# Taking the lifted scores one step later on VectorE, at the head of its step

### Which function is being tuned?

```python
# x: (8, 1024, 64), adj: (8, 1024, 1024), about 8 nonzero entries in a row, H = 8 heads of D = 64
h = jnp.maximum(_layernorm(x, axis=-1), 0.0)
x = x + _L0_gnn_ref(h, adj, Wq, bq, Wk, bk, Wv, bv, edge_bias, Wp, bp)

def _L0_gnn_ref(atom_embeddings, edges, Wq, bq, Wk, bk, Wv, bv, edge_bias, Wp, bp):
    q = (atom_embeddings @ Wq + bq).reshape(b, m, h, d)
    k = (atom_embeddings @ Wk + bk).reshape(b, m, h, d)
    v = (atom_embeddings @ Wv + bv).reshape(b, m, h, d)
    scores = jnp.einsum('bmhd,bnhd->bhmn', q, k) * scale
    scores = scores + jnp.transpose(edge_bias[edges], (0, 3, 1, 2))
    scores = jax.nn.leaky_relu(scores, NEG_SLOPE)
    mask = (edges > 0)[:, None, :, :]
    scores = jnp.where(mask, scores, -1000000000.0)
    attn = jax.nn.softmax(scores, axis=-1)
    out = jnp.einsum('bhmn,bnhd->bmhd', attn, v).reshape(b, m, h * d)
    return out @ Wp + bp
```

### What does the change do?

`take_scores(p, u)` moves from step `p` to step `p+1` of VectorE's loop, and from behind `mark`, `count_used` and `take_ranks` to a place right behind `invert` and `norm`, ahead of `copy_o`. GpSimd's `line` moves from one step behind the scores to two. No other lag changes; the instructions and their sizes stay the same.

```diff
-        KEYS_16, NATURAL, LINE, TURN, PV, NORM, TURN_O, PROJECT = -3, 1, 1, 3, 4, 5, 6, 7
+        KEYS_16, NATURAL, TAKE, LINE, TURN, PV, NORM, TURN_O, PROJECT = -3, 1, 1, 2, 3, 4, 5, 6, 7
...
                 if p is not None:
                     invert(p)
                     norm(p)
+                p = pair(s, TAKE)
+                if p is not None:
+                    for u in range(2):
+                        take_scores(p, u)
                 p = pair(s, TURN_O)
                 if p is not None:
                     copy_o(p)
...
                 if t is not None:
                     take_ranks(t)
-                p = pair(s)
-                if p is not None:
-                    for u in range(2):
-                        take_scores(p, u)
                 p = pair(s, NATURAL)
                 if p is not None:
                     copy_natural(p)
```

### What did one profiled run look like?

The page is one execution under the profiler, slowest core; times in us unless marked ns, Lnnn a source line. Parts: engine busy times, 40 slices in busy tenths (PEclk is TensorE's granted clock), DMA queues, the critical chain, the costliest instruction groups (busy, mean ns, idle before and its releaser), DMA issues.

```text
span 141.2 us, 4565 instructions; the slowest of 8 cores (139.5 to 141.2 us)
## 1 busy us (share of the span) xinstructions
PE 123.6 (88%) x1626; PEld 102.6 (73%) x1626; DVE 101.1 (72%) x420; ACT 96.5 (68%) x224; POOL 84.7 (60%) x159
## 2 busy tenths in 40 slices
PE   6998978889879999979599899897999989999930
PEld 2366746679769889968499789786888889877530
DVE  2697998896877879884924889786767779656610
ACT  3285989897957898879707887899179798344000
POOL 6941318899965889997823889794633654420000
PEclk9999999999999999999959999999999999999997
DMA  5799995074071004400801000000000000000001
GB/s 97 83 142 141 200 140 127 7 133 173 0 116 37 5 2 73 80 0 5 149 0 23 0 7 2 0 5 2 5 19 0 7 0 5 0 19 5 0 7 28
DMA packets 3229, 6.50 MB, mean 46 GB/s; under 512 B 1282, under 2 KB 1538, under 8 KB 3202
## 3 DMA queue, kind: packets, MB, share of 16 engines
q0 software_dynamic: 1296, 4.19, 20.1%
q1 hardware_dynamic: 1906, 1.97, 5.6%
HBM read 9.57 MB, written 0.79 MB: 73 GB/s over the span
## 4 chain that ended last, share of the span: by engine, by line
PE 43%; DVE 24%; issue 13%; ACT 12%; DMA 2%; SPq 0%; DVEq 0%; ACTq 0%
PE bank L1153 10%; PE bank L1172 6%; ACT q_full L1344 5%; PE bank L1135 5%; PE bank L1076 4%; DVE w L1510 4%; ACT steep L1323 3%; PE bank L1160 3%; DVE onehot L1473 2%; DMA x_rows<-x_by_tile 2%; DVE nat_sb L1526 2%; DVE t L1518 2%; PE bank L1111 2%; PE bank L1109 2%; PE bank L1112 2%
## 5 line engine op out<-in xcount | busy, mean ns | idle before, releaser
L893 POOL TENSOR_SCALAR w<-w,top_neg 128x256 f32<-128x256 f32 x64 | 33.8, 537 | 23.5 <-DVE top_neg L1510 23.3
L1510 DVE CUSTOM_DVE_ANT_0 w<-bank,steep 128x256 f32<-128x256 f32 x64 | 24.6, 421 | 16.8 <-issue 12.6
L1323 ACT ACTIVATE steep<-bank,beta 128x256 f32<-128x256 f32 x64 | 27.1, 483 | 4.8 <-PE bank L1112 3.9
L1307 ACT ACTIVATE t_sb<-bank 128x512 fp32r<-128x512 f32 x32 | 19.1, 606 | 10.7 <-PE bank L1046 7.1
L1111 PE MATMUL bank<-t_sb,q_hi 128*128 128x256 f32 x64 | 23.3, 365 | 0.0
L1153 PE MATMUL bank<-nat_sb,pt 128*64 128x65 f32 x512 | 22.4, 230 | 0.6 <-DVE o_norm L1547 0.5
L1351 ACT ACTIVATE pt<-bank 128x512 f32<-128x512 f32 x32 | 19.6, 613 | 2.8 <-PE bank L1135 2.8
L1135 PE MATMUL bank<-ident,w 128*128 128x128 f32 x128 | 19.7, 276 | 0.9 <-ACT pt L1351 0.9
L1153 PEld LDWEIGHTS bank<-nat_sb,pt 128*64 128x64 f32 x512 | 18.1, 140 | 2.9 <-issue 1.5
L916 POOL TENSOR_TENSOR q_lo<-q_full,q_hi 128x256 fp32r<-128x256 f32 x24 | 18.2, 757 | 2.0
L1112 PE MATMUL bank<-t_sb,q_lo 128*128 128x256 f32 x64 | 17.9, 279 | 0.0
(11 more groups left out here) (142 smaller groups left out, 243.6 us busy)
## 6 DMA issues: line engine op xcount, KB each, us to landing
adj_bf<-adj_both POOLq DMA_DIRECT2D x7, 512.0 KB, 6.4
adj_bf<-adj_both POOLq DMA_DIRECT2D x2, 256.0 KB, 8.6
stack_store<-h_stack SPq DMA_DIRECT2D x1, 512.0 KB, 5.1
wts<-weights SPq DMA_DIRECT2D x1, 386.0 KB, 4.9
wts<-weights SPq DMA_DIRECT2D x1, 260.0 KB, 4.7
x_rows<-x_by_tile SPq DMA_DIRECT2D x2, 128.0 KB, 2.8
x_res<-x_by_half SPq DMA_DIRECT2D x1, 256.0 KB, 3.4
out<-out_sb SPq DMA_DIRECT2D x8, 32.0 KB
```

What stands on the lines that cost most here:

```text
L893: nc.gpsimd.tensor_scalar(w[:, i, :], w[:, i, :], -1.0, top_neg[:, i:i + 1], ALU.mult, ALU.add)\
L1307: nc.scalar.activation(t_sb[:, t % 2].rearrange("p g t j -> p t g j")[:, 2 * f:2 * f + 2], keys_bank(t, f)[:, :].rearrange("p (t j g) -> p ...
L1323: nc.scalar.activation(steep[:, p % 2, u, :], row_banks[p % 2][:, SLOTS * u:SLOTS * u + SLOTS], ACT.Relu, bias=beta[:, p // PPT, u, p % PP ...
L1510: nc.vector.tensor_tensor_reduce(w[:, i, :], row_banks[p % 2][:, SLOTS * u:SLOTS * u + SLOTS], steep[:, p % 2, u, :], -LEAK, -LEAST, ALU.a ...
```

### How fast was the old version?

| what | value |
|---|---|
| time, median of 3 runs | 143.79 us |
| the profiled execution: its own time, and its span on the slowest core | 142.9 us, 141.2 us |
| spans of the 8 cores | 139.5 to 141.2 us |
| TensorE matmuls busy | 123.6 us, 88% of the span |
| VectorE, ScalarE, GpSimd busy | 101.1, 96.5, 84.7 us (72%, 68%, 60%) |
| TensorE's waits put down to VectorE, from 24 to 125 us | 5.9 us in all (2.1 + 1.0 + 0.8 + 0.5 + 0.5 + 0.5 + 0.5) |
| chain that ended last | PE 43%, DVE 24%, issue 13%, ACT 12% |

### What was expected?

The prediction took TensorE to bound the kernel in the steady stages. Of its 5.9 us of waits put down to VectorE, 3.9 us might be won; it counted 1.5 us and forecast 142.3 us, between 140.2 and 144.6.

### What happened to the run time?

New time over old: 0.957, so faster.

The kernel after took 138.12 us, the median of 4 runs (137.41 to 139.99), beside 144.46 us for the kernel before in the same session (143.42 to 146.54). The ratio is 0.957, with a 95% interval of 0.945 to 0.969: faster by 4.3%. The profiled execution has spans of 134.8 to 135.9 us on the 8 cores, against 139.5 to 141.2 us before.

A forecast was written before the change was run, and what follows sets the result against it.

The forecast's parts named there:

- the mechanism: VectorE, mid-step: the change takes away its stall for ScalarE's lift, 15 waits of 11.4 us in all.
- TensorE bounds the kernel and only its idle time can be won: Steady stages: TensorE busy 15.04 of 16 us at full clock, so reordering wins back only what is left.
- 1 us in 16: Steady stages, TensorE: the idle time left for a reordering to win back, about 1 us in 16.
- The copy of the turned output would come 0.4 us earlier in a step with a late lift: VectorE, step shown: copy starts near 90.8 instead of 91.17, 0.4 us earlier; TensorE waits there about 0.5 us.
- The discount: Gain cut from 3.9 to 1.5 us: steps without late lift win nothing, won waits often end in the next.
- the two thirds: TensorE's waits for VectorE, 24 to 125 us: if two thirds of 5.9 us vanished, 3.9 us won.
- GpSimd's later subtraction costs nothing: GpSimd, ahead of the turn: the later subtraction has over one step of slack, so nothing is charged.
- the last pair's longer chain: End of the kernel: the last pair's longer chain may cost some tenths of a microsecond.
- The strongest way to the other side: VectorE not late: takes delay copy and counts 0.8 us each step, about 147 us; slower by over 2%, chance 0.08.

### Why was the prediction wrong?

The prediction was 142.3 us (140.2 to 144.6), 1.5 us below the 143.79 us of before, with a chance of 0.22 that the kernel would be faster by over 2%. The kernel took 138.12 us, below the range, at a ratio of 0.957. The direction and the mechanism were right, the size was not.

**The main cause.** VectorE works its instructions in order. Before the change it stood still in the middle of its step until ScalarE had prepared the scores (the lift), which it needs before it can add them up (the takes). Its reads of the bank that TensorE shares for counts, ranks, turned outputs and projections came late by that stall, and TensorE, which bounds the kernel, waited for them. The changed kernel with nothing but this stall put back (a wait that does no work) had a ratio to before of 0.986 (0.975 to 0.996) in place of 0.957: two thirds of the gain were gone. On core 1, whose clock stayed at the upper level from 24 to 125 us, the span grew from 135.0 to 137.7 us, with 2.8 us more of TensorE waiting on VectorE. With the takes moved to the end of their own step, without a step of delay, the lift had time to end while VectorE copied: the stall fell from 16.6 to 3.7 us and the ratio was 0.963. What matters is thus the stall, not the step of delay by itself.

**TensorE bounds the kernel and only its idle time can be won: right.** On core 1 it was busy 93.0 of the 101 us from 24 to 125 us before and is busy 96.9 of them after. The stretch from which the prediction read its 1 us in 16 (busy 15.04 us, and 15.27 after) had less idle time than the whole, where 8 us in 101 stood idle.

**The copy of the turned output would come 0.4 us earlier in a step with a late lift: right.** It starts 1.53 us behind the turn in place of 1.91, and TensorE waits 0.15 us there in place of 0.53.

**The discount was the step that failed.** The prediction put TensorE's waits for VectorE at 5.9 us and the upper end of the gain at two thirds of them, 3.9 us. It then cut that to 1.5 us, because steps without a late lift would win nothing and a wait won back often ends in the next one. Neither loss came. On core 1 these waits fell from 6.1 to 1.7 us, 4.4 us or 72%, so that the two thirds were close, and the span fell by 4.6 us: nothing of what was won ended in a later wait. The lift was late in most steps: the prediction counted 15 waits of 11.4 us, but a second row of the same instruction has 6 more of 3.7 us, 21 in all for some 30 pairs. Half a microsecond or more each went also from waits that the sum had not looked at one by one, such as for the normalization ahead of the weighing (0.5 us to nothing) and for the mean of the columns, which VectorE makes in step 5 of its loop (0.9 us to nothing). TensorE's wait for ScalarE's copies of the queries grew only from 0.9 to 1.1 us.

**A term was missing: the clock.** The time is that of the slowest core, and before the change that was core 6, one of two cores whose granted clock fell around the first projection: 0.86 as the mean of 66 to 78 us, between the levels of 2.4 and 1.2 GHz. The 16 matmuls took 2.98 us there in place of 2.02, and core 6 was 1.6 us longer than core 1, which kept the upper clock. In the profiled execution of the kernel after no core fell there. The 5.3 us between the slowest cores' spans (141.2 and 135.9) are thus the 4.6 us of core 1 and the 1.6 us by which core 6 had been longer, less the 0.9 us by which the slowest core of after is longer than its core 1 (135.9 and 135.0): the slowest core explains 0.7 us beyond what the waits do. The other 1.0 us of the 6.3 us between the medians (144.46 and 138.12) lies between these profiled executions and the others, and no profile shows it. The Trainium skill says on its page "TensorE: Matmul & The Clock Gate" (Part 1) that a hardware block sets the clock "based on how busy the PE has been recently". The traces agree in part. Ahead of the fall on core 6 TensorE was busy only 1.01 of the 2 us from 68 to 70, and the kernel with GpSimd's subtraction alone moved (7.6 us of TensorE waits on VectorE, core 1) fell on all 8 cores, the changed one (1.7 us) on none. But the kernel with stall and takes both in the old place had 12.1 us of such waits and no fall there on any core, and core 1 of the kernel before, which kept its clock, was busy no more than 1.08 us in the same 2 us and had the same last wait of 0.55 us for VectorE's count. So the sum of the waits does not say whether the clock falls, and that the waits caused the fall was not tested.

**GpSimd's later subtraction costs nothing: right for the change as a whole, and it brings nothing either.** With GpSimd's subtraction alone one step later the ratio was 1.015 (1.003 to 1.028). With VectorE's change and the subtraction in its old step the time was 138.93 us beside 143.85, and core 1 had a span of 134.8 us beside 135.0 in the whole change. Nor did the last pair's longer chain cost the tenths that the prediction allowed for it: from the start of the last score product to the end core 1 took 16.5 us before (139.6 - 123.1) and 16.2 after (135.0 - 118.8).

**The strongest way to the other side, about 147 us, did not come.** It had the takes delay the copies in every step (its own terms, 20 uses of the bank at 0.2 us, would give 147.8 from 143.8). Instead TensorE's waits for the copied output fell from 3.7 us (2.1 + 0.8 + 0.5 + 0.3) to 1.2 (0.5 + 0.4 + 0.3) on core 1. In the old place, behind the copies, but one step late, the takes gave a ratio of 0.960 (0.950 to 0.971), as good as ahead of them. VectorE has time to spare once it no longer stalls: it waits 7.0 us for TensorE's products where it did not before.

**What stays open.** A third of the gain remained with the stall put back. The traces show the waits that stayed away then (those for the normalization and for the bias terms that VectorE picks in step 2, 0.5 us each, and half of the one for the column means), which fits with the takes no longer standing between the stall and the next normalization. The run meant to show it, stall and takes both in the old place, was slower than before (1.035), because it chained the takes to a lift one pair younger and TensorE's next scores to the takes (10.4 us of waits for them). The stall put back was also somewhat shorter than the old one (14.3 us, 13.6 + 0.7, against 16.6). So this share is argued and not shown, and its size is uncertain: on core 1 the stall took back 2.7 of 4.6 us.

The Trainium skill says on the same page (Part 1, under "Architectural detail") that VectorE and ScalarE are strict FIFO while TensorE's queue can pull weight loads ahead. For VectorE the trace agrees: before the change TensorE's products for one step's copy (`nat_sb`) ended at 88.71 us, while VectorE stood idle until 89.33, but the copy started only at 90.02, behind the stall and the takes.

### What carries over to other kernels?

On an engine that works in order, the place of a wait can matter more than its length: put the instruction that depends on the slowest fresh result last in the step, or one step later, so that nothing another engine needs stands behind it. Find out from the trace who waits on that engine, and where the bounding engine's idle time is put down to it, take the sum of those waits as the upper end of the gain, and go through them one by one: here 4.4 of 6.1 us came back, and no general discount was due. When a take is moved, follow its result to the buffer that it frees: with two alternating banks, one wait too many ahead of it turned a gain of 4% into a loss of 3.5%.

### What was not expected of the hardware?

Moving only GpSimd's subtraction one step back, which takes waits away from GpSimd, came with a granted clock of 0.86 on all 8 cores from 66 to 78 us and a ratio of 1.015 (1.003 to 1.028); in the kernel before, two cores had that fall. The same lag together with VectorE's change left all 8 cores at 1.00 in that stretch. Yet the kernel with stall and takes both in the old place, whose TensorE waited 12.1 us on VectorE on core 1, also had 1.00 on all 8 cores there. So a change in the order of work on an engine off the critical path can go with a different clock on TensorE; by which way was not shown.
